# Cross-attention units in two halves of six chunks, with row-split maxima, late query reading, one tile of sums, and head and weight preparation moved into the rounds

### What does this kernel compute?

```python
q_hk = (hidden_q @ Wq.T).reshape(b, s, H, K)                 # H = 16 heads
q_big = einsum('bshk,hkq->bshq', q_hk, w_kc_q)
q_r = einsum('bshq,hqr->bhsr', q_big, W_qr)
k_r = einsum('bld,hdr->bhlr', kv_rope, W_kr)
scores = einsum('bhsr,bhlr->bhsl', q_r, k_r)                 # 100 x 1444 for each head
attn = softmax(scores, axis=-1)
ctx_c = einsum('bhsl,bld->bhsd', attn, kv_rope)
ctx_lat = einsum('bhsd,hkd->bshk', ctx_c, w_kc_kv)
out = ctx_lat.reshape(b, s, H * K) @ Wo.T
# then layernorm, and a feed-forward: silu(x @ gate.T) * (x @ up.T) @ down.T
```

### What does the change do?

A unit is cut into two halves. A half issues six chunks, with the other items between them, and then its three pairs with the values. The other items have new places. The maxima take the high parts of the queries alone, one head in rows 0 to 63 and one in rows 64 to 127. The queries are computed as before but read from PSUM by ScalarE and VectorE only at the end of the unit ("query_read"), and their copy for the second score product is made by a DMA in place of VectorE. GpSimd adds the two halves of the sums into one tile, so that the sums are two products rather than four; the reciprocal is taken in place in PSUM. All 16 heads are prepared in the front. The gate and up weights are split into high and low parts by GpSimd during the self-attention rounds, no longer by ScalarE and VectorE in the first slot's units; their loads are cut into pieces with the head loads between them. In the opening the filler products (which only write to an unused bank) are more.

```diff
-        FILL_TURN, FILL_QUERY, FILL_MAX, FILL_ROW, FILL_CHUNK = 4, 2, 1, 4, 4
+        FILL_TURN, FILL_QUERY, FILL_MAX, FILL_ROW, FILL_CHUNK = 6, 6, 3, 4, 4
-        PREP_EARLY = 3 * (HX - 2)
+        PREP_EARLY = 3 * HX
-        late_loads = [(w_f1g[:], a["L1_ffn_w_gate"].rearrange("(c p) e -> p c e", p=P)),
...
+        late_loads = [(dst[:, c, :], a[name][c * P:(c + 1) * P, :]) for dst, name in
+                      ((w_f1g, "L1_ffn_w_gate"), (w_f1u, "L1_ffn_w_up")) for c in range(DC)]
+        late_loads += [(w_f1d[:, c:c + 2, :], a["L1_ffn_w_down"][c * P:(c + 2) * P, :].rearrange("(c p) e -> p c e", p=P))
+                       for c in range(0, FC, 2)]
-        def between(U, p):
-        def unit_items(g):
...
+        KEYS_AT = ((0, 2), (1, 0), (1, 3))
+        def extras(U, at):
+            j, u = divmod(U, UNITS)
+            extra = []
+            if at == 1 and U >= 1:
+                extra.append(("sums", U - 1, 0))
+            if j < SLOTS - 1:
+                if (u, at) in KEYS_AT:
+                    extra.append(("keys", j + 1, KEYS_AT.index((u, at))))
+                if (u, at) == (2, 1):
+                    extra.append(("turn", j + 1, 0))
+            if j > 0:
+                full = j < SLOTS - 1
+                if (u, at) == (0, 3):
+                    extra += [("out", j - 1, 0), ("ln5", j - 1, 0)]
+                if (u, at) == (1, 1):
+                    extra.append(("ln5_end", j - 1, 0))
+                if (u, at) == (1, 2):
+                    extra.append(("flip", j - 1, 0))
+                if full and u == 2 and at in (0, 2):
+                    extra += [("gate", j - 1, at // 2), ("up", j - 1, at // 2)]
+                if full and (u, at) == (2, 3):
+                    extra.append(("down", j - 1, 0))
...
+            return extra
+        def unit_items(U):
+            between = [maxima_of(U + 1, 1, 2) + extras(U, 0), extras(U, 1), maxima_of(U + 1, 5, 6) + extras(U, 2), extras(U, 3)]
+            items = maxima_of(U + 1, 0, 1)
+            for half in range(2):
+                n, g = U * NCH + CHUNKS * half, U * PAIRS + HALF_PAIRS * half
+                for k in range(0, CHUNKS, 2):
+                    items.append(("chunk", n + k, 0))
+                    if half == 0 and k == 0 and U > 0:
+                        items.append(("context", U - 1, 0))
+                    items.append(("chunk", n + k + 1, 0))
+                    if k < CHUNKS - 2:
+                        items += between[2 * half + k // 2]
+                        items += [("query", U + 2, 0)] if (half, k) == (1, 2) and U + 2 < NU else []
+                if half == 0:
+                    items += maxima_of(U + 1, 2, 4)
+                else:
+                    items += [("row", U + 1, 0)] if U + 1 < NU else []
+                    items += [("query_read", U + 2, 0)] if U + 2 < NU else []
+                items += [("pair", g + k, 0) for k in range(HALF_PAIRS)]
+                items += maxima_of(U + 1, 4, 5) if half == 0 else []
...
         def opening():
...
-            items = ends[:1] + [("turn", 0, 0)] + late + prep[:1] + [("query", 0, 0)] + ends[1:] + prep[1:2]
-            for k in range(MAXIMA):
-                items += maxima_of(0, k, k + 1) + prep[2 + k:3 + k]
-            return items + [("row", 0, 0), ("query", 1, 0)] + [("chunk", 0, 0), ("chunk", 1, 0)]
+            items = ends[:1] + late[:1] + [("turn", 0, 0)] + late[1:] + [("query", 0, 0), ("query_read", 0, 0)]
+            items += maxima_of(0, 0, 2) + [("query", 1, 0), ("query_read", 1, 0)] + maxima_of(0, 2, MAXIMA)
+            return items + [("row", 0, 0)] + ends[1:]
...
@@ sync: late loads and head loads in turn; the copy of the queries
-            for h in range(2, HX):
+            for h in range(2, early):
                 load_head(h)
...
+            for n, (dst, src) in enumerate(late_loads):
                 sp.dma_start(dst, src).then_inc(sem("late_weights"), 16)
+                if early + n < HX:
+                    load_head(early + n)
...
+                if what == "query_read":
+                    sp.wait_ge(sem("q_high"), i + 1)
+                    sp.dma_start(q_hm[i % 2][0:LAT, :], q_hl[i % 2][0:LAT, :]).then_inc(sem(f"q_again{i % 2}"), 16)
...
@@ tensor: maxima and sums
-                        for s in range(2):
-                            h = 2 * heads + s
-                            last = mm(out[0:T, s, 0:hi - lo], q_hl[i % 2][:, h * T:(h + 1) * T], keyT_hi[j][:, lo:hi])
+                        for s, q in enumerate((q_hl[i % 2][0:LAT, :], q_odd[i % 2][LAT:P, :])):
+                            last = mm(out[0:T, s, 0:hi - lo], q[:, heads * T:(heads + 1) * T],
+                                      keyT_hi[j][s * LAT:(s + 1) * LAT, lo:hi])
...
-                            parts = [psums[:, 0], psums[:, 1]]
+                            parts = [ptotal]
...
@@ vector
-                        V.tensor_copy(q_hm[i % 2][0:LAT, :], q_hl[i % 2][0:LAT, :]).then_inc(sem("q_again"), 1)
...
@@ gpsimd
+            def split_weights(n):
+                need(pool, "kT1_sb", SLOTS - 1)
+                pool.wait_ge(sem("late_weights"), 16 * len(late_loads))
+                high, low, w = split_piece(n)
+                G.tensor_scalar(w, w, WSCALE, 1.0, ALU.mult, ALU.mult).then_inc(sem("w_scaled"), 1)
+                pool.wait_ge(sem("w_scaled"), n + 1)
+                G.tensor_copy(high, w).then_inc(sem("w_high"), 1)
+                pool.wait_ge(sem("w_high"), n + 1)
+                G.tensor_tensor(low, w, high, ALU.subtract).then_inc(sem("w_split"), 1)
...
+                if p == PAIRS - 1:
...
+                    G.tensor_tensor(ptotal[0:KP, :], psums[0:KP, 0, :], psums[0:KP, 1, :], ALU.add)\
+                        .then_inc(sem("prob_sum"), 1)
...
+                if (stage, slot) in SPLIT_AT:     # after ("a1", n, "turn") of the last slot
+                    split_weights(SPLIT_AT[stage, slot])
```

More of the change, by code:

```diff
@@ L281, in decoder_kernel @@
         prob = [prob_ring[:, i, :, :] for i in range(4)]
-        drec = sb("drec", [P, HU])
-        psums_of = [score_room[:, 2 * i:2 * i + 2, :] for i in range(2)]
-        ctxn = [b[0][:].rearrange("p n c t -> p (n c t)") for b in (expq, reluq)]
+        psums = score_room[:, 0:2, :]
+        ptotal = sb("ptotal", [P, UQ])
+        ctxn = [[b[i][:].rearrange("p n c t -> p (n c t)") for b in (expq, reluq)] for i in range(2)]
         xTf = sb("xTf", [P, DC, 2 * T], F16)
@@ L417, in decoder_kernel @@
         NPAIR = NU * PAIRS
-        SUM_OPS = PAIRS - 1
+        SUM_OPS = PAIRS
         def added(g):
@@ L431, in decoder_kernel @@
         MAXIMA = UH // 2 * NPIECE
-        MAX_AT = (0, 1, 3, 4, MAXIMA, MAXIMA, MAXIMA)
+        CHUNKS = NCH // 2
         def maxima_of(U, lo, hi):
-            return [("max", U, k) for k in range(lo, hi)]
-        KEYS_AT = (0, 2, 4)
-        FFN = [("gate", 0), ("up", 0), ("gate", 1), ("up", 1)]
-        def between(U, p):
-            uses = []
-            j, u = divmod(U, UNITS)
[L445 to L457, removed]
@@ new lines, in maxima_of @@
+            return [("max", U, k) for k in range(lo, hi)] if U < NU else []
+        HALF_PAIRS = PAIRS // 2
+        ROTATE_HALVES = range(1, 17, 2)
+        KEYS_AT = ((0, 2), (1, 0), (1, 3))
+        def extras(U, at):
+            j, u = divmod(U, UNITS)
+            extra = []
[18 more added lines that the diff above has]
+                    extra.append(("down", j - 1, 0))
+                if full and (u, at) == (3, 0):
+                    extra.append(("final", j - 1, 0))
+                if full and (u, at) == (3, 2):
+                    extra.append(("final_end", j - 1, 0))
+            return extra
@@ new lines, in unit_items @@
+        def unit_items(U):
[18 more added lines that the diff above has]
+                items += maxima_of(U + 1, 4, 5) if half == 0 else []
+                if 2 * U + half in ROTATE_HALVES:
+                    items.append(("rotate", 0, HALF * 4 + ROTATE_HALVES.index(2 * U + half)))
@@ L488, in unit_items @@
             return items
         SPLITS = 2 * DC * 2
-        SPLIT_AT = [u * PAIRS + p for u in range(UNITS) for p in (PAIRS - 2, PAIRS - 1)]
+        SPLIT_AT = {(("a1", n, "turn"), SLOTS - 1): n for n in range(SPLITS)}
         def split_piece(n):
@@ L505, in opening @@
             ends = [("front_end", j, 0) for j in range(SLOTS)]
-            prep = [("prep", n, 0) for n in range(PREP_EARLY, 3 * HX)]
-            items = ends[:1] + [("turn", 0, 0)] + late + prep[:1] + [("query", 0, 0)] + ends[1:] + prep[1:2]
-            for k in range(MAXIMA):
-                items += maxima_of(0, k, k + 1) + prep[2 + k:3 + k]
-            return items + [("row", 0, 0), ("query", 1, 0)] + [("chunk", 0, 0), ("chunk", 1, 0)]
+            items = ends[:1] + late[:1] + [("turn", 0, 0)] + late[1:] + [("query", 0, 0), ("query_read", 0, 0)]
+            items += maxima_of(0, 0, 2) + [("query", 1, 0), ("query_read", 1, 0)] + maxima_of(0, 2, MAXIMA)
```

(86 more changed lines are left out.)

30 lines of the change are left out of this document (5 added, 25 removed).

### Where does the old version spend its time?

How to read it: one execution, slowest core, us unless ns; L and a number is a source line. 1 busy time by engine, 2 the same in 40 slices (tenths; PEclk the granted TensorE clock), 3 DMA queues, 4 the chain that set the end, 5 groups by cost and what they waited for, 6 DMA issues and landing times.

```text
span 530.9 us, 10693 instructions; the slowest of 8 cores (526.1 to 530.9 us)
## 1 busy us (share of the span) xinstructions
PE 483.3 (91%) x4138; PEld 346.0 (65%) x4138; DVE 339.5 (64%) x655; ACT 231.1 (44%) x638; POOL 257.2 (48%) x253
## 2 busy tenths in 40 slices
PE   3989899897999999888999889999999999999995
PEld 2956568785777676655556556776667766666574
DVE  1486857467558677864678777658767587576142
ACT  1723443124445565323545564445544355354411
POOL 9055501124394430010787786519756277586601
PEclk9999999999999999986999999999999999999998
DMA  7960000002112221370000000000000000000000
GB/s 209 289 156 1 2 1 1 0 3 70 36 36 70 70 71 50 93 238 0 1 2 11 5 2 1 1 8 17 1 0 2 5 19 1 1 2 2 2 1 15
DMA packets 13756, 19.86 MB, mean 37 GB/s; under 512 B 2523, under 2 KB 9976, under 8 KB 13578
## 3 DMA queue, kind: packets, MB, share of 16 engines
q1 hardware_dynamic: 13706, 19.18, 12.7%
HBM read 18.20 MB, written 0.41 MB: 35 GB/s over the span
## 4 chain that ended last, share of the span: by engine, by line
PE 69%; DVE 11%; ACT 10%; issue 5%; POOL 2%; DMA 1%; SPq 0%; ACTq 0%; DVEq 0%; POOLq 0%
PE psum L634 66%; ACT prob_ring L1025 3%; ACT probsT L1025 2%; PE psum L732 2%; DMA a_bo<-in_L_attn_bo 1%; ACT parts L1025 1%; DVE xf_tok L1251 1%; DVE q_hl L1482 1%; DVE pmax L1491 1%; PE psum L674 1%; ACT q_hl L1025 1%; DVE stat L1243 1%; ACT out_w L1025 1%; PE psum L846 1%; DVE kblock L1426 0%
## 5 line engine op out<-in xcount | busy, mean ns | idle before, releaser
L1025 ACT ACTIVATE prob_ring<-psum 120x400 f32<-120x400 f32 (+2 forms) x224 | 100.7, 467 | 156.9 <-PE psum L634 155.2
L1645 POOL TENSOR_TENSOR scores<-scores,prob_ring 120x800 f32<-120x800 f32 x63 | 120.0, 1905 | 28.0 <-ACT prob_ring L1025 23.3
L1491 DVE TENSOR_REDUCE pmax<-psum 100x2 f32<-100x960 f32 (+1 forms) x96 | 108.0, 1156 | 25.6 <-PE psum L634 25.5
L634 PE MATMUL psum<-prob_ring,ctx_tok 120*64 120x200 f32 (+1 forms) x768 | 75.6, 339 | 0.0
L634 PE MATMUL psum<-q_hl,hid 128*120 128x400 f16 (+1 forms) x192 | 67.7, 352 | 6.9 <-ACT prob_ring L1025 2.3
L634 PEld LDWEIGHTS psum<-prob_ring,ctx_tok 120*64 120x64 f32 (+1 forms) x768 | 50.8, 136 | 20.9 <-issue 7.6
L634 PE MATMUL psum<-hid,q_hl 128*100 128x480 f16 (+1 forms) x192 | 56.8, 377 | 6.5 <-DVE pmax L1491 2.0
L634 PEld LDWEIGHTS psum<-q_hl,hid 128*120 128x120 f16 (+1 forms) x192 | 25.2, 131 | 40.0 <-ACT prob_ring L1025 20.3
L1645 POOL TENSOR_TENSOR scores<-prob_ring 121x800 f32<-121x800 f32 x16 | 30.1, 1884 | 43.7 <-ACT prob_ring L1025 43.4
L634 PE MATMUL psum<-q_hm,kblock 65*121 65x400 f16 (+1 forms) x144 | 48.0, 334 | 0.0
L634 PE MATMUL psum<-ones,ident_b 128*128 128x256 bf16 x296 | 43.3, 281 | 0.0
(11 more groups left out here) (187 smaller groups left out, 872.9 us busy)
## 6 DMA issues: line engine op xcount, KB each, us to landing
prob_ring<-in_head_w SPq DMA_DIRECT2D x16, 288.0 KB, 3.1
f_W<-in_L_ffn_W SPq DMA_DIRECT2D x2, 1024.0 KB, 11.1
prob_ring<-in_head_w SPq DMA_DIRECT2D x16, 96.0 KB, 3.2
ctx_tok<-in_ctx SPq DMA_DIRECT2D x4, 360.0 KB
a_weights<-in_a_weights SPq DMA_DIRECT2D x1, 1024.0 KB
prob_ring<-in_head_w SPq DMA_DIRECT2D x16, 64.0 KB, 3.2
f_W<-in_L_ffn_w_gate SPq DMA_DIRECT2D x1, 1024.0 KB, 7.7
a_weights<-in_L_ffn_w_up SPq DMA_DIRECT2D x1, 1024.0 KB, 10.6
```

The costliest lines, as they stand in the source:

```text
L634: return nc.tensor.matmul(out, lhsT, rhs, start=start, stop=stop)
L1025: return nc.scalar.activation(out, in_, func, **kw)
L1491: V.tensor_reduce(pmax[:, 2 * heads:2 * heads + 2, piece:piece + 1], w[0:T, :, 0:chunk_at((piece + 1) * CPIECE) - chunk_at(piece * CPIECE) ...
L1645: G.tensor_tensor(psums[0:K, :, :], old[0:K, :, :], prob[g % 4][0:K, :, :], ALU.add)\
```

### What were the times without the change?

| what | value |
| --- | --- |
| time, median of 3 runs | 529.81 us (529.32 to 532.3) |
| the profiled execution's own time | 532.67 us |
| its span, slowest core (5) | 530.9 us |
| spans of the other cores | 526.1 to 530.5 us |
| mean granted TensorE clock, cores 4 and 5 | 0.984 |
| the same, the other cores | 0.995 to 0.998 |
| TensorE products busy | 483.3 us (91%) |
| VectorE busy | 339.5 us (64%) |
| ScalarE busy | 231.1 us (44%) |
| GpSimd busy | 257.2 us (48%) |
| exponentials of the chunks, ScalarE | 224 in 100.7 us, 467 ns each |
| maxima, VectorE | 96 in 108.0 us, 1156 ns each |
| adding of the probabilities, GpSimd | 63 in 120.0 us, 1905 ns each |
| a product of the maxima (480 columns), TensorE, median of one | 366 ns |
| block keys of the rounds, GpSimd | 32 in 26.5 us, 857 ns each |

### What did the forecast say?

It took TensorE, busy 58.3 of 60 us in the units, as the bound from about 250 us on. 529.8 minus 12 (units), minus 2 (opening and rounds, net) and nearly 3 (lost clock) gave about 513 us, range 503 to 526.

### Did it help?

The kernel now needs 7.7% more time.

The kernel became slower. It took 571.46 us (570.75 to 572.73) against 531.03 us for the kernel before on the same chip; the ratio is 1.077, with a 95% interval of 1.072 to 1.081.

The account below looks back on a forecast made before the run.

Parts of the forecast that it names:

- one hold of 3 us: In the rounds: block keys behind GpSimd's wait for the last late load may hold TensorE once for 3 us.
- the clock of 0.66 in the opening: Opening before: two thirds of the 16.1 us to the first chunk at clock 0.66, because head preparation stands between the maxima.
- The opening: minus 9 us: First maximum to first chunk: 16.1 us before; six reductions and the row need about 9, start 2 us earlier.
- nearly 3: Whole kernel: the lost clock of the slowest core gives back nearly 3 us more.
- Two heads more in the rounds: Attention rounds: the two heads moved there cost 4 us.
- the first maximum was to start 2 sooner: Opening: the first maximum can start 2 us earlier, counted within the minus 9.
- The units: minus 12 us: Steady part: maxima give back 18 us and sums 6; waits in the halves take 12 back.
- TensorE waits about 0.5 us in a half: Units, halves without feed-forward work between: six exponentials need 3.2 us, twelve score products about 2.0, items 0.4 to 0.9.
- the term for the exponentials: Units: TensorE's waits of about 0.5 us in some 24 halves give 12 us back.
- 0.20 us to an item of the maxima in place of 0.40: Units: if the two row halves overlap, each maxima item costs 0.20 us; 90 items give back 18 us.
- strongest way to the other side: Row halves do not overlap, halves still wait 12 us, rounds stall for GpSimd: about 535 us; slower had 0.11.

### Why was the prediction wrong?

The forecast was 513 us with a range of 503 to 526, faster at 0.82; the time was 571.5 us against 531.0, a ratio of 1.077. The kernel lost in two places: on its slowest core 33.5 us in the front and opening, and 7.2 in the units. In both TensorE stood idle in front of another engine's late result, and its clock then went to half.

- **Main cause, in the front: the late lowering of the heads.** VectorE no longer wrote a head's low parts in the head's own third step, but a step later, behind its work for the attention rounds. TensorE's second step of the next head waits for them, 0.4 to 2.2 us at a time, and behind such waits its clock went to half. That part of the change, made alone on the kernel before, took it from 530.3 to 548.6 us (ratio 1.034), with the units as fast as before. Put back in the changed kernel, together with the weight splits, it gave 544.7 us where the splits put back alone gave 563.7: 19.0 us, or 17.2 if each is set against the kernel before that was timed beside it. The prediction did not name this step at all; the lines stood in the diff and it counted nothing for them.
- **In the front, second: GpSimd.** The forecast was one hold of 3 us, since GpSimd waits for the last late load ahead of its block keys. The mechanism and the gap were right: 3.35 us on the slowest core. The price was not. Behind the gap the clock was half. Putting the splits back on ScalarE and VectorE gave 7.7 us, and starting GpSimd's pieces later, so that only its wait went, gave 10.0.
- **How the two share the loss is not settled.** In the changed kernel the clock fell first behind GpSimd's gap; on one core it had come back by 210 us and fell again behind a wait of 1.96 us for VectorE's low parts. With both put back the kernel was 26.8 us faster, of the 40.4 that it had lost. The 7.7 and 19.0 are what the two gave in this order. The late lowering alone was enough for a loss of 18 us; GpSimd's splits alone, with the lowering at once, were not run.
- **The price of half clock was left out.** In the same kernel after, between 176 and 256 us, three cores had a mean clock of 0.51, 0.68 and 0.81, and began their first chunk at 278.9, 269.7 and 263.2 us. A mean of 0.51 rather than 0.81 over 80 us means 48 us more spent at half (0.30 times 80, over 0.5); it moved the first chunk by 15.7 us, so a microsecond at half cost about 0.33 there. At that price, and this is an estimate, the 78 us at half of the slowest core are about 26 of the 33.5 us that it lost before its first chunk. The prediction read the clock of 0.66 in the opening of before as something that the change would remove, and asked nowhere what new gaps would do. The section "HAM oscillation — how this bites in real kernels" of the Trainium skill's page "TensorE: Matmul & The Clock Gate" says that waits between short bursts of products throttle the clock again. This trace agrees, with 0.54 in place of 0.34 us for the same product behind the gap.
- **The opening: minus 9 us.** The step read 16.1 us between the first maximum's product and the first chunk, and took 7 of them off for the head preparation that left. It read them on a core whose clock was at half for most of that stretch. Six of the eight cores of the kernel before needed 11.4 us for it, and after the change all eight needed 10.8. So the new order of the opening gave 0.5 us at full clock. The other 4.7 were the lost clock, which the sum took off once more as "nearly 3". Two heads more in the rounds were to cost 4 us, and the first maximum was to start 2 sooner. With splits and lowering put back the first maximum started at 233.1 to 234.4 us on the three cores that kept full clock, and at 232.1 to 233.8 on the eight before: about 1 us later, where 2 were forecast.
- **The units: minus 12 us was forecast, plus 7.2 came.** The failed step was "TensorE waits about 0.5 us in a half". The waits were not for the exponentials in a row of six chunks. One was for the queries read late: 14 waits, 14.7 us in the weight loads' row and 10.1 in the products'. The other was for GpSimd, which now adds one more total of about 1 us to each unit, and whose total TensorE asked for in the middle of the next unit's first half: 8.5 us in four waits, the longest 2.6, with three half-clock stretches of 6.8 us each behind them. With the first maxima moved behind two chunks the units went from 258.7 to 254.5 us, and the wait for the total grew to 16.3 us. With the sums asked for one place later as well they took 234.1 us, 17.4 us less than before the change. The gain was there; one place in the order gave it away. It was more than the 12 us forecast, and the term for the exponentials was too large: the products waited 0.7 us for them in the units of the changed kernel and 3.8 in this one, where the sum held 12.
- **The row halves do overlap, but an item was mis-sized.** The prediction gave 0.20 us to an item of the maxima in place of 0.40. The two products start within 0.01 us of one another, but the next product starts 0.34 us later (365.11 to 365.45), and its weight load, with 0.21 us idle before it, not sooner (365.44). Before, a pair took 0.41 us from start to start (346.02 to 346.43). So an item gave back about 0.07 us, or up to 0.17 where two pairs follow each other (281.82 to 282.06), and not 0.20: by this estimate 6 to 15 us in 90 items and not 18.

The prediction's strongest way to the other side was put at 535 us. It had the stall behind GpSimd and missed the clock and VectorE.

Not settled: why one core regains the full clock after 30 us and another with the same program after 78, while both are busy. Nor was the place of the sums changed without that of the maxima. Nor were the three repairs (lowering at once, splits back, maxima and sums later) all run in one kernel; their gains of 19.0, 7.7 and 21.2 us (the last from a single run) need not add up.

### What carries over to other kernels?

When TensorE is busy over 90% of a stretch of small products, look for each new semaphore wait that a reordering puts into its queue, and price it not by its length but with the half-clock time that may follow: here four waits of 5.4 us in all, put into the kernel before, cost 18. Read the stretch that a change is to shorten on a core at full clock, or the lost clock is counted as gain. When work is moved on to an engine that is only half busy, ask where in its order its next result is needed, and put the consumer a place later: one place for the sums took the units from 254.5 to 234.1 us.

### What did the runs show of the hardware?

- The clock fell to half behind gaps as short as 0.94 us (in three kernels), and on one core then stayed there for 58 us. On another core of the same execution an equal gap left it at 1.00. In the changed kernel it had a mean of 0.51 over 80 us of which TensorE was busy 78.1.
- Filling a gap of 3.4 us with 36 dummy products (4.1 us) kept the clock full there, but on the slowest core only until the next gap, 13 us later.
- The eight cores ran the same program and left half clock at different times, so that their spans went from 553.9 to 569.0 us, where those of the kernel before lay between 526.1 and 530.9.
- Two products in different halves of the rows run at the same time, 0.40 us for both where the pair took 0.57 in turn. A weight load for all rows behind them was not hidden: the next product started 0.34 us after the pair. The Trainium skill's page "TensorEngine Tiling (Array Packing)", section "Key Properties", says that changing the tiling mode drains TensorE. The idle 0.21 us ahead of that load agree with this.
- On GpSimd a float32 scaling of 128x512 took 0.62 us, the cast to float16 0.61 and the subtraction 1.15: of the three that I had sized at 1.2 us each, only the one with two inputs took that.
